# Joining the feed-forward block with the retention block, and moving its first layer into the tail of attention

**Profile.** One profiled execution on the slowest core, in us unless ns is written; L12 is line 12 of the kernel. 1 busy time (PEld: TensorE's weight loads), 2 busy tenths in 40 slices (PEclk: granted clock), 3 DMA queues, 4 the chain that ended last, 5 costly groups with the idle time before them and its releaser, 6 DMA issues. The chain is left out here.

```text
span 393.8 us, 6735 instructions; the slowest of 8 cores (388.5 to 393.8 us)
## 1 busy us (share of the span) xinstructions
PE 354.5 (90%) x2556; PEld 206.8 (53%) x2556; DVE 260.6 (66%) x452; ACT 248.2 (63%) x462; POOL 88.8 (23%) x142
## 2 busy tenths in 40 slices
PE   8687799999999999999998787679999999997882
PEld 3244333333333333333342485469999999996651
DVE  0998989899999999999201243423554265579584
ACT  1399168888888888888979323345344534762562
POOL 2811100010100408020101212223232324151344
PEclk9999979999999999999999899589999999998555
DMA  7100085000001000000000000000000000000000
GB/s 175 52 0 0 6 270 172 8 27 4 30 2 29 5 19 14 10 24 3 30 6 25 2 0 0 2 2 0 2 2 1 2 0 2 2 0 0 3 0 27
DMA packets 10568, 9.38 MB, mean 24 GB/s; under 512 B 4936, under 2 KB 7656, under 8 KB 10408
## 3 DMA queue, kind: packets, MB, share of 16 engines
q1 hardware_dynamic: 9064, 8.86, 7.7%
q10 hardware_dynamic: 1472, 0.09, 0.2%
HBM read 8.45 MB, written 0.32 MB: 22 GB/s over the span
## 5 line engine op out<-in xcount | busy, mean ns | idle before, releaser
L455 DVE TENSOR_REDUCE b_half_max<-b_tile_ps 128x2 f32<-128x1024 f32 x128 | 151.2, 1216 | 12.9 <-PE b_tile_ps L522 12.5
L397 ACT ACTIVATE b_early<-b_tile_ps 128x512 f32<-128x512 f32 (+1 forms) x236 | 136.1, 634 | 29.0 <-PE b_tile_ps L648 16.9
L648 PE MATMUL b_tile_ps<-b_q,b_k 64*128 64x512 f32 x256 | 89.1, 452 | 0.7 <-DMA b_q<-b_shift_t 0.7
L522 PE MATMUL b_tile_ps<-b_k,b_q 64*128 64x512 f32 x256 | 83.1, 460 | 4.3 <-DVE b_half_max L455 3.4
L574 PE MATMUL b_out_ps<-b_early,b_v 128*9 128x256 f32 (+1 forms) x888 | 76.8, 418 | 2.7 <-ACT b_outs L359 1.3
L648 PEld LDWEIGHTS b_tile_ps<-b_q,b_k 64*128 64x128 f32 x256 | 37.1, 187 | 56.1 <-ACT b_early L397 46.6
L299 POOL TENSOR_TENSOR held_attended<-b_outs,a_xt 128x512 f32<-128x512 f32 x7 | 8.9, 1273 | 148.0 <-DMA a_xt<-inverse_rows 148.0
L522 PEld LDWEIGHTS b_tile_ps<-b_k,b_q 64*128 64x128 f32 x256 | 34.1, 187 | 13.5 <-DVE b_half_max L455 8.9
L574 PEld LDWEIGHTS b_out_ps<-b_early,b_v 128*9 128x9 f32 x888 | 13.2, 88 | 43.6 <-issue 21.3
L1143 ACT ACTIVATE d_qkv<-d_ps 128x256 f32<-128x256 f32 x32 | 12.0, 382 | 31.5 <-DVE d_by_sin L1299 31.5
L1388 DVE SCALAR_TENSOR_TENSOR d_state<-d_state,held_keep,d_ps 128x512 f32<-128x512 f32 x14 | 10.5, 748 | 30.6 <-PE d_ps L1608 29.6
(11 more groups left out here) (221 smaller groups left out, 508.4 us busy)
## 6 DMA issues: line engine op xcount, KB each, us to landing
a_xt<-inverse_rows SPq DMA_DIRECT2D x7, 256.0 KB
held_wqkv<-in_wqkv SPq DMA_DIRECT2D x1, 1536.0 KB, 8.8
a_xt<-in_xT SPq DMA_DIRECT2D x2, 256.0 KB, 4.8
b_early<-in_cos SPq DMA_DIRECT2D x2, 256.0 KB, 6.5
b_early<-in_sin SPq DMA_DIRECT2D x2, 256.0 KB, 7.0
b_q<-b_shift_t SPq DMA_DIRECT2D x32, 4.0 KB
held_residual<-in_x SPq DMA_DIRECT2D x1, 512.0 KB, 8.3
held_w<-in_w SPq DMA_DIRECT2D x2, 256.0 KB, 7.2
```

Source lines behind the costliest of these rows:

```text
L397: nc.scalar.activation(target, source, ACT.Exp, scale=float(1.0 / np.sqrt(np.float32(HD)))).then_inc(probs_ready, at_once)
L455: nc.vector.tensor_reduce(half_max[:, u % 2, qb, keys, at - 1:at + 1], max_ps[:, bank - 1:bank + 1], AX.X, ALU.max).then_inc(max_read, 1)
L522: nc.tensor.matmul(max_ps[:, m % MAX_BANKS], q[rows_of(hh), pair_of(j, hh), first:first + P], k_[rows_of(hh), pair_of(j, hh), keys * N:(ke ...
L648: nc.tensor.matmul(scores_of(n), k_[rows_of(h), pair_of(j, h), kb * P:(kb + 1) * P], q[rows_of(h), pair_of(j, h), half * N:(half + 1) * N] ...
```

**Timings so far.**

| what | value |
| --- | --- |
| time before, median of 3 runs | 396.68 us (394.19 to 402.87) |
| the profiled execution, its own time | 395.61 us |
| its span, slowest of 8 cores | 393.8 us (388.5 to 393.8) |
| TensorE (PE) busy | 354.5 us (90%) |
| VectorE (DVE) busy | 260.6 us (66%) |
| ScalarE (ACT) busy | 248.2 us (63%) |
| GpSimd (POOL) busy | 88.8 us (23%) |
| mean granted TensorE clock of the slowest core | 0.934 |

**Computes.**

```python
# layer 0: softmax attention, 16 heads of 8, rotary positions, then norm
x = _layernorm(x + attn(x, wq, bq, wk, bk, wv, bv, wo, bo))
# layer 0: feed-forward, 128 -> 512 -> 128
h = jax.nn.relu(jnp.einsum('bsh,hi->bsi', x, W1) + b1)
x = _layernorm(x + jnp.einsum('bsi,ih->bsh', h, W2) + b2)
# layer 1: retention, 8 heads of 128
Q, K, V = _rope(X @ W_Q), _rope(X @ W_K), X @ W_V          # per head
Q, K, V = (jax.nn.silu(Q), jax.nn.silu(K), jax.nn.silu(V))
D = jnp.where(diff >= 0, GAMMA ** jnp.maximum(diff, 0).astype(jnp.float32), 0.0)
A = jnp.einsum('bhqc,bhkc->bhqk', Q, K) * D
out = (jnp.swapaxes(A, -2, -1) @ V).sum(axis=1)            # then a group norm
x = _layernorm(x + out)
# layer 1: a coupling net of small layers, three cycles, and the last norm
x = _layernorm(x + _L1_ffn_ref(x, ...))
```

**Modification.**

- The feed-forward block and the retention block become one block. All PSUM is one tensor that both blocks index, and the feed-forward's buffers are laid over retention's.
- In attention's tail the first norm's root and reciprocal (Sqrt on ScalarE, reciprocal on VectorE) become an addition and a power of -0.5 on GpSimd. The turn of the normed tile stands ahead of the last sums' matmul, and VectorE, not ScalarE, copies it out. The four matmuls of tile 0's first feed-forward layer stand between and behind the matmuls of the last sums and inverses, and three of the four ReLUs follow in the same block.
- The joined block starts with the output projection of tile 1. Of tile 1's second layer, one quarter stands between the k projection and the turn of q of chunk 0, three quarters between the turns of q and k.
- The first quarter of the first 512 normed tokens is turned and copied first, so that chunk 0 is split from it alone.
- The last norm (of tile 1) takes its statistics behind the rotary products of chunk 0, its root is again a power on GpSimd, its scaling stands on VectorE behind the masks of chunk 0, and its transposes on TensorE between the q and the k projection of chunk 1. Chunk 0's sums wait for the copy of them, since both use one PSUM bank.

```diff
+HIDDEN_BANK, HIDDEN_IN_TAIL = 2, 3
...
+            def invert_deviation():
+
+                pool.wait_ge(stats_ready, 1)
+                nc.gpsimd.tensor_scalar(with_eps[:], mean_var[:, :, 1], EPS, None, ALU.add).then_inc(with_eps_ready, 1)
+                pool.wait_ge(with_eps_ready, 2)
+                nc.gpsimd.tensor_tensor(inverse[:], with_eps[:], less_half[:], ALU.pow).then_inc(inverse_ready, 1)
+
             for u in range(UNITS):
+                if u == UNITS - 1:
+                    invert_deviation()
                 if u > 0:
                     divide(u - 1)
...
+                    nc.gpsimd.tensor_tensor(held["xb_second"], held["residual"][:, 0], held["bo"][:].rearrange("p (c d) -> p c d", c=CPT), ALU.add)
+            pool.wait_ge(normed, 1)
+            nc.gpsimd.tensor_tensor(held["x1b_first"], x1[:, 0], held["b2"][:].rearrange("p (c d) -> p c d", c=CPT), ALU.add)
...
-            act.wait_ge(eps_set, 1)
-            act.wait_ge(stats_ready, 1)
-            nc.scalar.activation(deviation[:], mean_var[:, :, 1], ACT.Sqrt, bias=eps[:, 0:1]).then_inc(deviation_ready, 1)
             read_out(UNITS - 1)
-            act.wait_ge(x1_turned, 1)
-            nc.scalar.activation(x1t[:, 0], turn_ps, ACT.Copy)
+            for f in range(HIDDEN_IN_TAIL):
+                act.wait_ge(h_done, f + 1)
+                nc.scalar.activation(hidden[:, f], h_ps[:, f], ACT.Relu, bias=held["b1"][:, f:f + 1])
...
-            dve.wait_ge(deviation_ready, 1)
-            norm_apply(nc.vector, y1, lambda c: x1[:, 0, c:c + 1], deviation[:], inverse[:], mean_var, norm_chain, Count(), normed)
+            dve.wait_ge(inverse_ready, 1)
+            scale_by(nc.vector, y1, lambda c: x1[:, 0, c:c + 1], inverse[:], mean_var, normed)
+            dve.wait_ge(x1_turned, 1)
+            nc.vector.tensor_copy(x1t[:, 0], turn_ps).then_inc(x1t_ready, 1)
...
-            for part in range(2):
-                apply(UNITS - 1, CPB - 1, part)
+            def spread_out(f):
+
+                if f == 0:
+                    pe.wait_ge(probs_ready, SCORES)
+                    pe.wait_ge(x1t_ready, 1)
+                nc.tensor.matmul(h_ps[:, f], held["w1"][:, f * P:(f + 1) * P], x1t[:, 0], start=True, stop=True).then_inc(h_done, 1)
+
+            turn_first()
+            apply(UNITS - 1, CPB - 1, 0)
+            spread_out(0)
             flip_last_sums()
-            turn_first()
+            spread_out(1)
             spread_last_inverses()
+            spread_out(2)
+            spread_out(3)
...
-def project_out_and_ffn(nc, held):
...
-                start(1, t, y_done, x1b_ready, t + 1)
-                norm_stats(nc.vector, y2, stats[1], mean_var[1], chain[0], Count(t + 1), stats_ready[1], passed)
-                finish(1, t, t + 1, t + 1)
...
+            def keep_x2(t):
+                pool.wait_ge(ffn_normed[SECOND_NORM + t], 1)
+                at = slice(place(t) * CPT, (place(t) + 1) * CPT)
+                nc.gpsimd.tensor_tensor(x2b[:, at], x2[:, t], gb[:].unsqueeze(1).broadcast_to([P, CPT, DIM]), ALU.add)
+
+            def invert_late_deviation():
+
+                pool.wait_ge(ffn_stats_ready[LATE_NORM], 1)
+                nc.gpsimd.tensor_scalar(ffn_deviation[LATE_NORM][:], ffn_mean_var[LATE_NORM][:, :, 1], EPS, None, ALU.add).then_inc(ffn_half_set, 1)
+                pool.wait_ge(ffn_half_set, 2)
+                nc.gpsimd.tensor_tensor(ffn_inverse[LATE_NORM][:], ffn_deviation[LATE_NORM][:], ffn_half[:],
+                                        ALU.pow).then_inc(ffn_deviation_ready[LATE_NORM], 1)
+
...
             nc.gpsimd.memset(eps[:], EPS).then_inc(eps_set, 1)
-
-            for primed in (xt_high_ready, xt_ready):
-                pool.sem_inc(primed, 2)
+            nc.gpsimd.memset(ffn_half[:], -0.5).then_inc(ffn_half_set, 1)
+            pool.wait_ge(ffn_normed[FIRST_NORM], 1)
+            nc.gpsimd.tensor_tensor(x1b[1], x1[:, 1], b2, ALU.add).then_inc(x1b_ready, 1)
+            fetch(0)
 
             def centre(part):
...
                 rotate(c)
+                if c == 0:
+                    fetch(1)
+                    keep_x2(0)
+                    invert_late_deviation()
+                if c == 1:
+                    keep_x2(1)
                 if c < CPB - 2:
 
                     pool.wait_ge(made["v"], c * HALVES + HALVES)
-                    fetch(0, c + 2)
+                    fetch(c + 2)
                 if c in steps:
...
+            def ffn_root(s):
+                act.wait_ge(ffn_stats_ready[s], 1)
+                nc.scalar.activation(ffn_deviation[s][:], ffn_mean_var[s][:, :, 1], ACT.Sqrt, bias=eps[:, 0:1]).then_inc(ffn_deviation_ready[s], 1)
+
+            for f in range(HIDDEN_IN_TAIL, FB):
+                relu(0, f)
             act.wait_ge(eps_set, 1)
+            load_table(ACT.Sqrt)
+            ffn_root(FIRST_NORM)
+            act.wait_ge(x1_turned, 1)
+            nc.scalar.activation(x1t[:, 1], turn_ps, ACT.Copy).then_inc(x1t_ready, 1)
+            ffn_root(SECOND_NORM)
+            for f in range(3):
+                relu(1, f)
+            act.wait_ge(x2_turned, 1)
+            nc.scalar.activation(x2t[:, tokens(0)], product_ps[:, N - P:], ACT.Copy).then_inc(x2t_ready, 1)
+            relu(1, 3)
+            act.wait_ge(x2_turned, 2)
+            nc.scalar.activation(x2t[:, N:2 * N - P], turn_ps[:, 0:N - P], ACT.Copy).then_inc(x2t_ready, 1)
+            load_table(ACT.Silu)
             activate(0, 0, 0)
             activate(0, 0, 1)
             read_flip(0, 0)
+            read_flip(0, 1)
             read_v(0, 0)
-            read_flip(0, 1)
             before = {7: ((root, 0), (group_root, 1))}
             after = {4: ((square, 0),), 5: ((group_root, 0),), 6: ((square, 1),)}
             for c in range(CPB):
                 k, ahead = c % 2, c < CPB - 1
...
+            def take_ffn_stats(s, y, product, base):
+
+                nc.vector.tensor_tensor(y, product.rearrange("p (c d) -> p c d", c=CPT), base, ALU.add).then_inc(ffn_chain[s], 1)
+                dve.wait_ge(ffn_chain[s], 1)
+                for c in range(CPT):
+                    last = nc.vector.bn_stats(ffn_stats[s][:, c], y[:, c])
+                last.then_inc(ffn_chain[s], 1)
+                wait_apart(dve, ffn_chain[s], 2, passed)
+                for c in range(CPT):
+                    last = nc.vector.bn_aggr(ffn_mean_var[s][:, c], ffn_stats[s][:, c])
+                last.then_inc(ffn_stats_ready[s], 1)
+
+            def invert_and_scale(s, y, out):
+
+                dve.wait_ge(ffn_deviation_ready[s], 1)
+                nc.vector.reciprocal(ffn_inverse[s][:], ffn_deviation[s][:]).then_inc(ffn_chain[s], 1)
+                dve.wait_ge(ffn_chain[s], 3)
+                scale_by(nc.vector, y, out, ffn_inverse[s], ffn_mean_var[s], ffn_normed[s])
+
+            dve.wait_ge(wo_done, 1)
+            take_ffn_stats(FIRST_NORM, y1, product_ps, held["xb_second"])
+            invert_and_scale(FIRST_NORM, y1, lambda c: x1[:, 1, c:c + 1])
+            dve.wait_ge(y_done, 1)
+            take_ffn_stats(SECOND_NORM, y2, y_ps[0], x1b[0])
+            invert_and_scale(SECOND_NORM, y2, lambda c: x2[:, 0, c:c + 1])
             for z in range(2):
                 rope(0, 0, z)
             decay_q(0, 0)
+            dve.wait_ge(y_done, 2)
+            dve.wait_ge(x1b_ready, 1)
...
+                if c == 0:
+                    dve.wait_ge(ffn_deviation_ready[LATE_NORM], 1)
+                    scale_by(nc.vector, y2, lambda c: x2[:, 1, c:c + 1], ffn_inverse[LATE_NORM], ffn_mean_var[LATE_NORM], ffn_normed[LATE_NORM])
                 if ahead:
...
 
+            def project_out():
+
+                for c in range(CPT):
+                    for j in range(GROUPS):
+                        last = nc.tensor.matmul(product_ps[:, c * P:(c + 1) * P], attended[:, GROUPS + j, c * P:(c + 1) * P], wo[:, j],
+                                                start=(j == 0), stop=(j == GROUPS - 1))
+                last.then_inc(wo_done, 1)
+
+            def spread_out(f):
+                nc.tensor.matmul(h_ps[:, f], ffn1[:, f * P:(f + 1) * P], x1t[:, 1], start=True, stop=True).then_inc(h_done, 1)
+
+            def gather_in(t, c):
+                for f in range(FB):
+                    prod = nc.tensor.matmul(y_ps[t][:, c * P:(c + 1) * P], hidden[:, f, c * P:(c + 1) * P], ffn2[:, f],
+                                            start=(f == 0), stop=(f == FB - 1))
+                if c == CPT - 1:
+                    prod.then_inc(y_done, 1)
+
+            project_out()
+            pe.wait_ge(h_ready, FB - HIDDEN_IN_TAIL)
+            for c in range(CPT):
+                gather_in(0, c)
+            pe.wait_ge(ffn_normed[FIRST_NORM], 1)
+            for c in range(CPT):
+                last = nc.tensor.transpose(turn_ps[:, c * P:(c + 1) * P], x1[:, 1, c], ident[:])
+            last.then_inc(x1_turned, 1)
+            pe.wait_ge(x1t_ready, 1)
+            for f in range(3):
```

(150 more changed lines are left out.)

29 lines of the change are left out of this document (15 added, 14 removed).

**Estimate beforehand.** The prediction took a serial chain of TensorE, VectorE and ScalarE as the bound. Its terms, 12.8 (first included) + 1.7 = 14.5 us, less about 0.7 for handovers, gave 13.8 us, so 383 us, range 378.5 to 389.

**Effect.** New time over old: 0.962, so faster.

The changed kernel takes 382.36 us (median of 4 runs, 380.84 to 383.6); its ratio to the kernel before is 0.962, with a 95% interval of 0.955 to 0.969. Beside other runs of the kernel before it came to 0.959 (0.954 to 0.964). The profiled execution took 381.28 us.

What follows compares the result with a forecast made beforehand.

Steps and rivals of the forecast that it cites:

- The chain, not an engine's throughput: Where the change acts, a serial chain of TensorE, VectorE and ScalarE bounds the kernel; TensorE idles between 244.3 and 250.46 us.
- First term: Attention's tail: four hidden-layer matmuls (3.67 us) move into gaps, output projection starts at about 224.1 instead of 226.96, 2.9 us.
- Second term: Retention's first projection at about 237.7 instead of 250.46 us, no longer behind tile 1's second layer and last norm: 12.8 us earlier.
- Third term: First projection to chunk 0's sums: moved work fills waits, clock holds, 16.5 instead of 18.2 us, another 1.7.
- the risk: Late norm inside chunk 0: mask, power, scaling, transposes, copy in a row, perhaps 1.5 us of waiting, counted in.
- The power on GpSimd: The norms' power on GpSimd has no row in the profile; only the late one lies near the path.
- From chunk 1 on nothing changes: Retention from chunk 1 on was expected to stay as before.
- The way to a slower kernel: Retention: denser TensorE stream loses its clock; if most of 144 projection matmuls did, some 15 us added, about 398; slower 0.03.
- new handovers: About 0.7 us taken off the summed gain of 14.5 us, leaving 13.8 us.

**Why the prediction was right, and where its accounts were off.**

The main cause of the gain is order, and TensorE's clock is the second. From the end of the last exponential to chunk 0's sums the kernel before took 48.5 to 53.3 us by core (mean 51.1) and the changed one 37.3 in every core. With the order of before and TensorE's waits filled with matmuls that nobody reads, so that the granted clock stayed at 1.00, it took 46.3 in every core. So of 13.8 us in the mean, 9.0 are order (46.3 to 37.3) and 4.8 are clock (51.1 to 46.3, 2.2 to 7.0 by core). In the slowest core, which sets the time, it was 15.3 us (52.6 to 37.3): 9.0 order and 6.3 clock.

The order's 9.0 us split further, all at a clock of 1.00:

- 2.1 us are attention's tail: the changed kernel with the old tail and one unread matmul in it took 9.3 us from the exponential to the output projection, against 7.2, and 383.76 us in all against 381.70.
- 5.7 us are the second layer and the last norm of tile 1 inside chunk 0: with both put back ahead of the first projection, and the wait filled, the way from output projection to chunk 0's sums took 35.8 us (22.1 and 13.7), against 30.1 (13.8 and 16.2). What each of the two gives was not measured.
- 1.2 us is what is left between that kernel and the kernel before with its waits filled, over the same way (35.8 and 36.9): one block instead of two, and how the second tile's work is set out in it. These two were not taken apart.

Point by point:

- **The chain, not an engine's throughput, was the bound: right.** The engines' busy times hardly changed (PE 354.5 to 350.4 us, the others within 3 us), and the span fell by 14.5 us, from 393.8 to 379.3.
- **First term, the output projection 2.9 us earlier because the hidden matmuls move into gaps of attention's tail: right in kind, mis-sized twice.** It came 3.66 us earlier in the profiled cores (223.30 for 226.96). At equal clock the tail's order gave 2.1 us, less than the 2.9; the other 1.5 (10.9 to 9.3 us from the exponential to the output projection in the slowest core) were clock, which the term did not have. That the two misses partly cancel is luck. The sum kept the old durations for the tail's matmuls. The 32 that spread the inverses took 1.94 us in the slowest core before and 1.08 after. Before, the granted clock had fallen in the tail in six of eight cores. This is core 1 of the kernel before, TensorE's tail (L603 the last sums, L613 the inverses), then windows of 2 us:

```profile
215.14 1.05 PE L574 MATMUL b_out_ps<-b_early,b_v 128*9 128x512 f32 x8 [0.79 <-ACT b_early L397]
217.28 1.03 PE L603 MATMUL b_tile_ps<-held_of_sum,b_outs 128*128 128x4 f32 x8 [1.10 <-issue]
...
218.79 1.94 PE L613 MATMUL b_tile_ps<-held_ident,b_inverted 128*32 128x128 f32 x32
```

```profile
214.00:216.00 2.00, 1.21 (x12) 0.12 (x8) 0.00 (x0) 1.98 (x3) 0.00 (x0) 1.00 0.00 0
216.00:218.00 2.00, 0.90 (x11) 0.75 (x7) 1.23 (x5) 1.17 (x3) 0.00 (x0) 1.00 0.00 0
218.00:220.00 2.00, 2.00 (x31) 1.70 (x34) 0.32 (x2) 0.60 (x1) 0.00 (x0) 0.65 0.00 0
220.00:222.00 2.00, 0.92 (x17) 0.48 (x10) 0.69 (x1) 0.00 (x0) 0.24 (x2) 0.50 0.00 0
222.00:224.00 2.00, 2.00 (x3) 0.95 (x4) 0.00 (x0) 0.05 (x1) 2.00 (x2) 0.50 0.03 8
```

  TensorE was busy 1.21 and 0.90 of 2.00 us and then ran at half clock, right through the hidden matmuls at the head of the next block. The prediction named the clock for retention only and missed it here.
- **Second term, retention's first projection 12.8 us earlier, the first term included: right.** It was 13.3 (237.15 for 250.46); the 0.5 more come from the first term's 0.8, less small differences. The term stands on one reading, that nothing in chunk 0's projection needs tile 1.
- **Third term, the stretch from the first projection to chunk 0's sums from 18.2 to 16.5 us in spite of 4.5 us more matmul work, since a busy TensorE keeps its clock: right in size (16.2), with its two parts hidden in one number.** At full clock and in the old order the stretch takes 13.7 us. So the clock gives 4.5 us in the cores that had 18.2 (1.3 to 2.0 in those with 15.0 and 15.7), and the moved work costs 2.6. The 1.7 us forecast were a net of a large gain and a loss, and it holds for the slowest core; a core with 15.0 us before lost 1.2 in this stretch.
- **The last norm of tile 1, now inside chunk 0, as the risk, with perhaps 1.5 us of waiting counted in: too high.** TensorE waited 0.42 us for its scaled tile (L1582). This is the view of waits, engine PE, of the changed kernel from the output projection to chunk 0's sums (who waited for whom: us in total, times, longest):

```profile
PE ps L1512 <- ACT d_qkv L1035: 0.8, 1, 0.8
PE ps L1535 <- ACT held_wqkv L1087: 0.7, 1, 0.7
PE ps L1502 <- POOL held_xt_low L905: 0.6, 1, 0.6
PE ps L1582 <- DVE e_centred L704: 0.4, 1, 0.4
PE ps L1550 <- DVE held_wqkv L704: 0.3, 1, 0.3
PE ps L1530 <- PEq L100: 0.3, 1, 0.3
```

- **The power on GpSimd, priced at nothing since only the late one lies near the path: right.** It costs more than the root and the reciprocal it replaces, 1.04 us for 128x4 (behind an addition of 0.25) against 0.30 and 0.18 (without the 1.28 us of a table load), but both powers stand in slack. The late one ended at 249.3 us while VectorE was at chunk 0's second mask until 250.4, and the first one was done 4.4 us before the last exponential ended (211.8 and 216.1 us), which is what lets the transposes stand ahead of the last sums. The late one, and who runs beside it:

```profile
248.22 1.05 POOL L891 TENSOR_TENSOR c_inverse<-c_deviation,c_less_half 128x4 f32<-128x4 f32 x1
...
249.73 0.69 DVE L1326 TENSOR_TENSOR d_am<-ps,held_mask 128x512 f32<-128x512 f32 x1 [0.20 <-PE ps L1522]
...
250.34 1.11 DVE L704 TENSOR_SCALAR e_centred<-e_squares,c_mean_var,c_inverse 128x128 f32<-128x128 f32 x4
```

- **From chunk 1 on nothing changes: right to the chunk loop's end, 0.9 us off behind it.** From chunk 0's sums to chunk 5's it took 65.4 us before and 65.2 after. From there to the end the kernel before took 59.8 us in every core, the changed one 59.8 to 60.7, and 60.7 in the slowest core. Why was not tested.
- **The way to a slower kernel, retention losing its clock under a denser stream: did not come.** The granted clock was 1.00 from 216 to 318 us in the changed kernel's slowest core. The forecast's price for it, some 15 us "if most lost it", was also too low by its own figures: 144 projection matmuls at 0.43 instead of 0.23 us are 28.8 us, so 15 us is about half of them.
- **The time, 383 us: 382.36 measured.** The terms summed to 14.5 us, and the slowest core's span fell by 14.5, but not by the same parts: at chunk 0's sums 15.3 us had been gained, 0.8 more than the sum, and the 0.9 us lost behind the chunk loop took that back. The 0.7 us taken off for new handovers has no such place. The mechanism held; that the totals agree this closely is in part luck.

**What to carry to other kernels.**

Where a block ends with a serial tail, look for what the next block's first work truly needs: here it was one quarter of one tile, and the rest of the tail could run inside the next block's own waits at 2.6 us for what had stood 8.3 us in the way. Before giving such a gain to the new order, run the old order with its waits filled: a third of this gain was TensorE's clock, and of the old tail's extra cost one idle matmul brought back all but 2.1 us. A stretch that differs from core to core in one run (15.0 to 18.2 us from the first projection to chunk 0's sums in the kernel before) was here a sign that the clock was in it: with TensorE's waits filled it was 13.7 us in all eight.

**What the runs showed of the hardware.**

In attention's tail the granted clock fell with no pause of TensorE longer than 1.10 us. In core 1 of the kernel before the waits ahead of the fall were 0.79 and 1.10 us, between short matmul groups (1.05 and 1.03 us); in core 2 of the same run the same waits stood, the clock stayed at 1.00, and the stretch took 9.3 instead of 12.0 us. One unread matmul in the wait of 1.1 us kept the clock at 1.00 there in all 16 profiled cores of the two kernels that had it (the kernel before with its waits filled, and the changed kernel with the old tail and this matmul). The Trainium skill, "TensorE: Matmul & The Clock Gate", "Part 1: The HAM clock gate", has the half clock as the default state, which activity lifts, and says that the moment at which it rises varies from run to run. The trace agrees on the first: 0.50 behind the pause of 4.0 us before the last transposes in the kernel before, 1.00 with that pause filled. On the second it shows the like between the cores of one run: the same code took 12.0 us at a fallen clock in core 1 and 9.3 at 1.00 in core 2.
